# Selective-scan block in Trainium2: y in blocks of 8 tokens, paired ScalarE instructions, gating spread over two groups

**Profiler page.** The page is one execution under the profiler, slowest core; times in us unless marked ns, Lnnn a source line. Parts: engine busy times, 40 slices in busy tenths (PEclk is TensorE's granted clock), DMA queues, the critical chain, the costliest instruction groups (busy, mean ns, idle before and its releaser), DMA issues. The chain is left out here.

```text
span 511.5 us, 8271 instructions
## 1 busy us (share of the span) xinstructions
PE 392.4 (77%) x3229; PEld 244.4 (48%) x3229; DVE 449.0 (88%) x456; ACT 420.8 (82%) x440; POOL 157.3 (31%) x82
## 2 busy tenths in 40 slices
PE   6846775373947787868787998979787969799986
PEld 5413432151505363635454473636454646457575
DVE  5399697999999999999899779799959998997974
ACT  4198799959799899999799798999999998987120
POOL 2021252606464515243252323323214121120012
PEclk8867756575876898999899596899959988959999
DMA  6020000000000000202011001010101010000302
GB/s 207 12 82 1 21 1 0 21 1 9 15 1 22 0 22 1 64 0 63 1 61 43 1 2 41 1 42 1 42 0 44 1 42 1 22 21 1 104 22 82
DMA packets 14433, 14.32 MB, mean 28 GB/s; under 512 B 886, under 2 KB 14396, under 8 KB 14396
## 3 DMA queue, kind: packets, MB, share of 16 engines
q1 hardware_dynamic: 14096, 13.67, 8.5%
q10 hardware_dynamic: 300, 0.15, 0.1%
HBM read 9.62 MB, written 4.19 MB: 27 GB/s over the span
## 5 line engine op out<-in xcount | busy, mean ns | idle before, releaser
L611 DVE TENSOR_TENSOR_SCAN hs<-da,carry,hs 128x1024 f32<-128x1024 f32 x64 | 161.1, 2529 | 0.0
L611 DVE TENSOR_TENSOR_SCAN hs<-da,hs 128x1024 f32<-128x1024 f32 x64 | 153.2, 2407 | 0.3
L320 ACT ACTIVATE da<-z_ps 128x1024 f32<-128x1024 f32 x128 | 128.6, 1031 | 29.4 <-PE z_ps L779 29.2
L341 ACT ACTIVATE da<-da,a_t 128x1024 f32<-128x1024 f32 x128 | 136.6, 1139 | 3.7 <-DVE hs L595 2.2
L779 PE MATMUL z_ps<-dsp,sel 96*128 96x512 bf16 x256 | 88.5, 455 | 55.6 <-ACT da L320 50.5
L265 POOL TENSOR_TENSOR hs<-da 128x1024 f32<-128x1024 f32 x36 | 74.7, 2076 | 171.1 <-DVE hs L611 126.2
L330 ACT ACTIVATE hs<-da 128x1024 f32<-128x1024 f32 x88 | 93.9, 1067 | 0.5
L804 PE MATMUL y_ps<-hs,c_seg 128*32 128x128 f32 x1984 | 65.6, 288 | 18.3 <-DVE hs L611 13.3
L804 PEld LDWEIGHTS y_ps<-hs,c_seg 128*32 128x32 f32 x1984 | 56.3, 116 | 30.6 <-DVE hs L611 17.2
L779 PEld LDWEIGHTS z_ps<-dsp,sel 96*128 96x128 bf16 x256 | 18.8, 104 | 104.4 <-ACT da L320 85.2
L271 POOL TENSOR_TENSOR rstd<-vpe,half 128x2 f32<-128x2 f32 x16 | 48.6, 3037 | 49.4 <-DVE vpe L503 49.4
(11 more groups left out here) (127 smaller groups left out, 464.7 us busy)
## 6 DMA issues: line engine op xcount, KB each, us to landing
xp<-L_attn_x SPq DMA_DIRECT2D x14, 256.0 KB, 2.6
xe<-L_attn_x SPq DMA_DIRECT2D x14, 256.0 KB, 2.6
out<-xe SPq DMA_DIRECT2D x12, 256.0 KB, 2.2
hs<-L_attn_x SPq DMA_DIRECT2D x1, 1024.0 KB, 6.0
out<-hs SPq DMA_DIRECT2D x4, 256.0 KB, 2.1
wx<-L_attn_Wx SPq DMA_DIRECT2D x1, 288.0 KB, 4.0
yy<-L_ffn_weight SPq DMA_DIRECT2D x1, 256.0 KB, 4.8
wgn<-L_attn_Wg SPq DMA_DIRECT2D x1, 256.0 KB, 3.0
```

Of the source, the lines that this page charges most:

```text
L320: nc.scalar.activation(da[:, U % SLOTS, :], z_ps[:, U % 2, :], ACT.Softplus).then_inc(d_ready, 1)
L341: nc.scalar.activation(da[:, U % SLOTS, :], da[:, U % SLOTS, :], ACT.Exp, scale=a_t[:, h:h + 1]).then_inc(a_ready, 1)
L611: nc.vector.tensor_tensor_scan(hs[:, G % 2, j, :], da[:, U % SLOTS, :], hs[:, G % 2, j, :], start, ALU.mult, ALU.add).then_inc(h_ready, 1)
```

**Timings so far.**

| what | value |
|---|---|
| median of 3 runs | 513.2 us (512.82 to 513.57) |
| the profiled execution's own time, its span | 513.39 us, 511.5 us |
| busy in the span: TensorE, VectorE, ScalarE, GpSimd | 392.4, 449.0, 420.8, 157.3 us |
| VectorE: 128 scans | 161.1 + 153.2 us |
| ScalarE: 128 softplus, 128 exponentials, 88 squares | 128.6, 136.6, 93.9 us |
| ScalarE: a copy of 512 columns, a tanh of 1024 (from the timeline) | 0.58 us, 1.02 us |
| mean granted TensorE clock | 0.83 of full speed |

**Task.**

```python
xn = layernorm(x)
B_ssm, C_ssm, db = split(xn @ Wx)                    # 128, 128 and 32 columns
delta = softplus(db[..., :, None] + B_ssm[..., None, :])
# for each of 32 heads and 128 states, along the 2048 tokens:
h = exp(delta * A) * h + delta * delta
y = einsum('blhn,bln->blh', h, C_ssm)
s = ((y[..., None] + xn.reshape(b, l, 32, 8) * Dp[:, None]).reshape(b, l, 256) * sigmoid(xn @ Wg + bg)) @ Wo
scale = mean(abs(weight)); w_t = clip(round(weight / scale), -1, 1) * scale
out = x + s * silu(xn @ w_t.T + bias)
```

**Change tried.**

- The sub-block of y goes from 16 to 8 tokens. A matmul of y now moves 8 heads x 8 tokens, four of them (not two) fill each 32 rows of the bank, and both halves of a group lie in one bank of 512 columns. One mask and one sum serve a group. C lies in another layout (`c_seg`, `c_view`), for which `project_c` takes four matmuls of 128 columns instead of two of 256.
- From group 2 on softplus and squares are issued two units at a time on ScalarE, which does squares 0 to 5 of a group; GpSimd does 6 and 7. The eight units of group 1 have six squares on VectorE.
- ffn is computed in the bank of y. Within a loop pass VectorE's casts of the delta split, the normalization and the gating operations come later, and the product with the gate, the output projection and the last product of a step go to the pass after.
- In the opening, the delta split of steps 2 and 3 is done as a pair, the mean of the ternary weights is taken before the scans, the projection of C comes earlier, and eight dummy matmuls stand between transposes.

```diff
-SUB = 16
+SUB = 8
...
         z_ps = ps("z_ps", [P, 2, SEG])
-        y_ps = ps("y_ps", [P, 512])
-        m0 = ps("m0", [P, 512])
-        m12 = ps("m12", [P, 2, 512])
+        yg = ps("yg", [P, 2, 512])
+        ms = ps("ms", [P, 512])
+        cd = ps("cd", [P, 512])
+        y_ps, g_ps = yg[:, 0, :], yg[:, 1, :]
...
         def on_pool(G):
-            return (0, 4) if G == 0 else (1, 4, 6) if G <= STEPS else (1, 6)
+            return (0, 4) if G == 0 else (6, 7)
 
         def on_dve(G):
-            return (1, 2, 3, 5) if G == 0 else ()
+            return (1, 2, 3, 5) if G == 0 else (0, 1, 2, 3, 4, 5) if G == 1 else ()
...
+        def c_view(T, tiles):
+            first = STEP // BLK * (T % STEPS)
+            return c_seg[:, T // STEPS % 2, first:first + STEP // BLK * tiles, :].rearrange(
+                "p b (j m l) -> p (b j) m l", j=2, l=SUB)[:, :, 0:5:4, :]
+
+        def c_source(src):
+            return src.rearrange("p (a i l) -> p a i l", i=2, l=SUB)
...
-            nc.gpsimd.memset(c_seg[:, :, :, 1, :], 0.0).then_inc(setup_p, 1)
+            nc.gpsimd.memset(c_seg[:, 0, :, :], 0.0).then_inc(setup_p, 1)
             for T in range(EARLY):
                 p_rstd(T)
-            for j in range(HG):
-                square(j)
+            nc.gpsimd.memset(c_seg[:, 1, :, :], 0.0).then_inc(setup_p, 1)
+            square(0)
+            p_rstd(EARLY)
+            square(4)
             for G in range(GROUPS):
+                if G > 0:
+                    pool.wait_ge(h_ready, HG * G + 1)
                 if G > 0 and (G - 1) // STEPS % 2 == 0:
                     last_states(G - 1)
-                if G >= 5:
-                    pool.wait_ge(h_ready, HG * G + 2)
-                    e_out(G - 5)
+                if 0 < G < GROUPS - EARLY:
+                    p_rstd(G + EARLY)
+                if G >= STEPS + 2:
+                    pool.wait_ge(h_ready, HG * G + 3)
+                    e_out(G - STEPS - 2)
                 if G + 1 < GROUPS:
-                    square(U + 1, HG * G + 3)
-                if G + 6 < GROUPS:
-                    p_rstd(G + 6)
-                if G + 1 < GROUPS:
-                    square(U + 4, HG * G + 5)
                     square(U + 6, HG * G + 7)
+                    square(U + 7, HG * G + 8)
+            e_out(GROUPS - STEPS - 2)
             e_out(GROUPS - STEPS - 1)
...
-            def softplus(U):
-                act.wait_ge(z_ready, U + 1)
+            def softplus(U, n=1):
+                act.wait_ge(z_ready, U + n)
                 if U >= SLOTS:
-                    act.wait_ge(h_ready, U - SLOTS + 1)
-                nc.scalar.activation(da[:, U % SLOTS, :], z_ps[:, U % 2, :], ACT.Softplus).then_inc(d_ready, 1)
-
-            def square(U):
+                    act.wait_ge(h_ready, U - SLOTS + n)
+                nc.scalar.activation(da[:, U % SLOTS:U % SLOTS + n, :], z_ps[:, U % 2:U % 2 + n, :], ACT.Softplus
+                                     ).then_inc(d_ready, n)
+
+            def square(U, n=1):
                 G, j = U // HG, U % HG
-                if j in on_pool(G) or j in on_dve(G):
-                    return
-                act.wait_ge(d_ready, U + 1)
+                act.wait_ge(d_ready, U + n)
                 if G >= 2:
-                    act.wait_ge(y_ready, PARTS * (G - 1))
+                    act.wait_ge(y_ready, G - 1)
                     act.wait_ge(carry_done, carries(G - 2))
-                nc.scalar.activation(hs[:, G % 2, j, :], da[:, U % SLOTS, :], ACT.Square).then_inc(b_act, 1)
+                nc.scalar.activation(hs[:, G % 2, j:j + n, :], da[:, U % SLOTS:U % SLOTS + n, :], ACT.Square
+                                     ).then_inc(b_act, n)
...
                 if more:
                     nc.scalar.preload_act_table_set("softplus")
-                    softplus(U)
-                    softplus(U + 1)
-                    softplus(U + 2)
-                    square(U)
-                    softplus(U + 3)
-                    square(U + 1)
-                    square(U + 2)
-                    softplus(U + 4)
-                    square(U + 3)
-                    softplus(U + 5)
-                    square(U + 4)
-                    softplus(U + 6)
-                if EARLY <= Tc < GROUPS:
-                    p_c(Tc)
+                if G == 0:
+                    for j in range(HG):
+                        softplus(U + j)
+                elif more:
+                    softplus(U, 2)
+                    square(U, 2)
+                    softplus(U + 2, 2)
+                    square(U + 2, 2)
+                    softplus(U + 4, 2)
+                    square(U + 4, 2)
+                    softplus(U + 6, 2)
...
-                    square(U + 5)
-                    softplus(U + 7)
-                    square(U + 6)
-                    square(U + 7)
                     nc.scalar.preload_act_table_set("exp_and_others")
                 if Te >= 0:
                     e_tanh(Te)
...
+                if base:
+                    base_copy((G + 2) // STEPS, 0)
+                    base_copy((G + 2) // STEPS, 1)
...
                 if more:
                     decay(U + 6)
+                if EARLY <= Tc < GROUPS:
+                    p_c(Tc)
+                if more:
                     decay(U + 7)
-                if (G + 2) % STEPS == 0 and G + 2 < GROUPS:
-                    base_copy((G + 2) // STEPS, 0)
-                    base_copy((G + 2) // STEPS, 1)
...
-            def y_mask(Y, bank=y_ps[:, :], dst=ym[:, :]):
-                dve.wait_ge(y_ready, Y + 1)
-                if Y > 0:
-                    dve.wait_ge(y_done, Y if Y < PARTS * LASTG else PARTS * LASTG)
-                nc.vector.tensor_tensor(dst.rearrange("p (a l) -> p a l", l=SUB),
-                                        bank.rearrange("p (a l) -> p a l", l=SUB),
-                                        mask[:, None, :].to_broadcast([P, 512 // SUB, SUB]), ALU.mult).then_inc(y_masked, 1)
-
-            def y_sum(Y, src=ym[:, :]):
-                G, p = Y // PARTS, Y % PARTS
-                first = H * (G // STEPS % 2) + HG * (G % STEPS)
-                dve.wait_ge(y_masked, Y + 1)
-                tiles = TILES // PARTS
-                nc.vector.tensor_reduce(y_tok[:, tiles * p:tiles * p + tiles, first:first + HG],
-                                        src.rearrange("p (t h l) -> p t h l", t=tiles, l=SUB), AX_X, ALU.add
-                                        ).then_inc(y_done, 1)
+            def mask_of(dst, src, cols):
+                return nc.vector.tensor_tensor(dst.rearrange("p (a l) -> p a l", l=SUB), src.rearrange("p (a l) -> p a l", l=SUB),
+                                               mask[:, None, :].to_broadcast([P, cols // SUB, SUB]), ALU.mult)
+
+            def sum_of(G, first, tiles, src):
+                col = H * (G // STEPS % 2) + HG * (G % STEPS)
+                return nc.vector.tensor_reduce(y_tok[:, first:first + tiles, col:col + HG],
+                                               src.rearrange("p (t h l) -> p t h l", t=tiles, l=SUB), AX_X, ALU.add)
+
+            def y_mask(G):
+                dve.wait_ge(y_ready, G + 1)
+                if G > 0:
+                    dve.wait_ge(y_done, G)
+                mask_of(ym[:, :], y_ps, 512).then_inc(y_masked, 1)
+
+            def y_sum(G):
+                dve.wait_ge(y_masked, G + 1)
+                sum_of(G, 0, TILES, ym[:, :]).then_inc(y_done, 1)
...
+            def ternary_sum():
+                dve.wait_ge(w_in[3], 16)
+                own(nc.vector.scalar_tensor_tensor(prod[:, :], wf, -1.0, wf, ALU.mult, ALU.max))
+                own(nc.vector.reduce_sum(wstat[:, 0:1], prod[:, :], AX_X))
+                marks["wsum"] = vs[0]
+
             def setup(G, j):
                 if (G, j) == (0, 0):
...
+            pair_hi(0)
             p_stats(4)
             p_vpe(4)
+            pair_mid(0)
             p_stats(5)
             p_vpe(5)
+            pair_low(0)
+            pair_hi(1)
             p_norm(4)
+            pair_mid(1)
             p_norm(5)
+            pair_low(1)
+            ternary_sum()
             for U in (1, 2, 3):
                 square(U)
             for G in range(GROUPS):
                 Tn, Tx, Te, i = G + 5, G + 6, G - STEPS, G - GROUPS + STEPS
+                chain, last = EARLY <= Tn < GROUPS, G == LASTG
                 for j in range(HG):
                     scan(HG * G + j)
+                    if G == 0 and j == 1:
+                        p_stats(EARLY)
+                        p_vpe(EARLY)
+                    if G == 0 and j == 2:
+                        dve.wait_ge(c_first, 1)
+                        dve.wait_ge(setup_p, 2)
+                        c_copy(0, 2, c_bank[0])
+                        c_copy(2, 2, c_bank[1])
                     if G == 0 and j == 3:
                         square(5)
+                    if G == 0 and j == 4:
                         p_hi(4, proj_first[4])
```

(239 more changed lines are left out.)

199 lines of the change are left out of this document (85 added, 114 removed).

**After the run.** Run time went down by 5.0%.

The changed kernel took 488.2 us (median of 4 runs, 486.2 to 489.0) against 513.4 us (512.8 to 513.8): ratio 0.950, 95% interval 0.947 to 0.953. The profiled execution took 487.95 us, its span is 486.2 us.

The account below looks back on a forecast made before the run. The prediction took VectorE to set the pace, ScalarE close behind. From 513 us it took 20 (passes) and 15 (waits), added 7 (squares) for 485, plus some 4 for late z: 489 us, range 473 to 509.

Parts of the forecast that it names:

- Fewer masks and sums: VectorE's passes over y: one mask and one sum per group instead of two, 15 pairs go, 20 us off.
- VectorE stays the longer engine: Steady groups: VectorE sets the pace with 449.0 us busy of 511.5, ScalarE follows closely with 420.8.
- Later requests: VectorE's waits for the mix (12.6 us), tanh (8.2) and before the split's casts (10.3): half, 15 us, comes back.
- TensorE pays 48 us: y on TensorE: doubled records make a group about 7 us instead of 3.9, some 48 us more, with room in general.
- late z costs 4 us: Late units of z, behind the y block, cost ScalarE some 4 us, an estimate added to the sum.
- Six squares on VectorE: Group 1: six squares on VectorE add 7 us, partly hidden by the ScalarE squares they replace.
- Pairs on ScalarE: ScalarE saves a start-up of about 0.14 us on each of 98 pairs, 14 us in all, outside the sum.

**Why the prediction's time was right and its reasons mostly were not.**

The forecast was 489 us, the time 488.2 us, the direction right. The main cause of the gain is the order of the requests: later casts of the delta split and gating spread over two groups. With the casts put back early the changed kernel took 496.7 us, with the gating put back into one pass 500.0 us, with both 512.8 us, ratio 0.998 to the kernel before. So 24.6 of the 25.2 us hang on the order: without it the other parts gain nothing. That the order alone, with blocks of 16 tokens, would have given as much was not tried. Neither was the part that TensorE's clock has in it (below).

- **Fewer masks and sums, 20 us off VectorE: the size was right, its worth was not.** The passes fell from 39.7 to 20.3 us. But the prediction took a microsecond of VectorE's work for a microsecond of time. Blocks of 8 tokens alone, in the kernel before, gave 520.1 us (ratio 1.014), and 19.0 us of sums put back into the changed kernel cost 3.0 us.
- **VectorE stays the longer engine: wrong.** From 160 to 440 us ScalarE is busy for 275 of 280 us after the change, VectorE for 252. The prediction compared busy times of the whole span (449.0 us for VectorE, 420.8 for ScalarE); in the middle ScalarE had been ahead before, 262.0 to 257.3 us.
- **Later requests give half of VectorE's waits back, 15 us: the right part of the change, the wrong size and the wrong place.** The three waits counted, for the mix, for tanh and before the casts, summed to 31.1 us before and to 30.2 us after. Where the late requests paid was ScalarE, which stood idle for 71.9 us of the span; with both orders put back it stood for 90.5 us, as in the kernel before (90.7). Its softplus, for one, waited 9.8 us for z, and 18.1 us with both put back; before it was 29.2 us, so a part of that fall does not hang on the order. The step that failed is the reading of idle time as an account of one engine: in the timelines a late cast and a late z stood behind the same matmuls of y and C, and VectorE waited 3.4 us and ScalarE 2.5 us for them.
- **TensorE pays 48 us, late z costs 4 us: wrong.** A group's y took 3.99 us of work instead of 3.9, because records with half the columns followed each other in half the time (16 ns instead of 31). What the doubled records did bring are pauses inside the blocks of y, 19.6 us in all, which by their place next to the loading of instructions probably are waits for code. Late z did not get worse: the softplus waited less for it. TensorE's busy time fell from 392 to 356 us, with the granted clock at 0.96 instead of 0.88 from 160 to 440 us.
- **The clock, a rival that stays open.** The prediction counted the clock only as room for TensorE's extra work, yet it moved with the time: from 160 to 440 us it was 0.95 and 0.96 where the kernel took 482.6 us (single units) and 488.2 us, 0.93 at 491.2 us (added sums), 0.90 and 0.91 at 496.7 and 500.0 us (one order put back), 0.88 at 512.8 us (both) and 513.4 us (before), 0.85 at 530.6 us (GpSimd's squares moved alone). Whether the lower clock made the waits or the waits the lower clock, no run shows.
- **Six squares on VectorE, 7 us: right.** Ten squares take 12.4 us where four took 4.7 us.
- **Pairs on ScalarE, 14 us, left out of the sum: leaving them out was right, the 14 us were not there.** Single units in place of pairs gave 482.6 us, no slower, and ScalarE's busy time went from 414.3 to 415.4 us. A softplus of 1.02 us was followed by a square 0.90 us after its start, so there is hardly a start-up to save.
- **Not foreseen:** the scans took 14.1 us less. Moving GpSimd's squares out of their way is a part: by itself, in the kernel before, it took 4.9 us off the scans. Most of the rest goes with the order, for with both orders put back the scans took 309.0 us, 8.8 of the 14.1 us more. It is not the cause of the gain by itself, as the moved squares alone made the kernel before slower (530.6 us, ratio 1.037).

That the sum came within 1 us is luck: one term that was too large, the passes, stood in for one that was too small, the order.

**What to carry to other kernels.**

Where two engines are both nearly full and a third serves both in order, look first at what each request queues behind, and let the consumer ask one or more units of work after the producer could have delivered; until that was done here, 20 us of passes taken off VectorE bought nothing (520.1 us). To tell work from order, put the saved work back by itself and undo the order by itself: here the one cost 3 us and the other nearly all of the 25.

**What the runs showed of the hardware.**

A scan that starts while GpSimd is in the middle of a square takes longer by about what the square still has to do. One of them, in the timeline of the kernel before (start, length, instruction):

```profile
364.48 1.90 POOL L265 TENSOR_TENSOR hs<-da 128x1024 f32<-128x1024 f32 x1 [2.31 <-DVE hs L611]
364.81 3.71 DVE L611 TENSOR_TENSOR_SCAN hs<-da,hs 128x1024 f32<-128x1024 f32 x1
```

The square ran until 366.38, 1.57 us into the scan, and the scan took 3.71 us where its like took 2.28. The Trainium skill (SBUF — State Buffer, Who interferes with whom) states that a VectorE instruction with two inputs in SBUF contends with a GpSimd instruction that reads SBUF, and that the order of issue decides which of the two blocks the other; the trace agrees, 3.71 against 2.28 us. In the kernel before, all 24 scans of more than 2.5 us started while GpSimd was in a square or in the last product of a step. Beside GpSimd's work on `rstd`, with operands of 128x2, the scans kept their 2.26 to 2.34 us. The other way round, in the changed kernel a square that started 0.07 us ahead of a scan took 8.4 us, over three scans of 2.26 to 2.27 us.

Matmuls of y with 64 moving columns follow each other twice as fast as those with 128 (records 16 against 31 ns apart, both at full clock), so at these sizes their doubled number cost no work (66.3 against 65.6 us over the span). It did cost pauses: all 15 of TensorE's stops inside a block of y after the change end 1.2 to 1.6 us after 16 KB of instructions have landed, 19.6 us together. Two ScalarE instructions of 1024 columns in a row cost nearly the same as one of 2048: over 98 pairs the busy time differs by 1.1 us.
